# Decay rows spread on the chip from one row, the triangle compared from them, and the start's loads and projections reordered

### Which function is being tuned?

```python
def step(carry, qkv):                       # 512 steps, 16 heads of 32; GAMMA = 0.99
    S_K, C_QV, G = carry
    q_t, k_t, v_t = qkv
    C_prev = GAMMA * C_QV
    k_C = jnp.einsum('bhk,bhkv->bhv', k_t, C_prev)
    G = GAMMA * G + k_t[..., :, None] * k_C[..., None, :]
    S_K = GAMMA * S_K + k_t[..., :, None] * k_t[..., None, :]
    C_QV = C_prev + q_t[..., :, None] * v_t[..., None, :]
    S_C = jnp.einsum('bhij,bhjv->bhiv', S_K, C_QV)
    return (S_K, C_QV, G), jnp.einsum('bhk,bhkv->bhv', q_t, S_C - G)

# x is (16, 512, 128) float32; _tlin(x, w, s) = (x @ w.T) * s, hidden width 512
x = x + _layernorm(attn(_layernorm(x)))     # q, k, v = x @ Wq, x @ Wk, x @ Wv; out @ Wo
h = silu(_tlin(n, w1)) * _tlin(n, w2)       # n = _layernorm(x)
h = gelu(_tlin(h, h1)); h = gelu(_tlin(h, h2))
x = x + _layernorm(_tlin(h, w3))
```

### Which lines change?

The host no longer writes `kappa_row` and `tri` for all partitions. ScalarE's queue loads one row of 512 decays, TensorE multiplies a column of ones with it into PSUM, ScalarE copies that to `kappa_row`, and VectorE compares its first 128 columns with a value per partition, `below`, to get `tri`. The warm-up is thirteen products. The queue brings unit 1's x after the fourth weight piece, and the late table is `gain` alone. Unit 0's second k and v projection moves from slot -1 to slot 0, behind the first scores, and the first two q and k projections come ahead of the first k and v. Unit 1's norm, transposes and first three projection groups each start one slot later than before.

```diff
+FIRST_PROJ = (0, 0, 0, 1, 1, 1, 2, 2)
+FIRST_ORDER = [("qk", 0), ("qk", 1), ("kv", 0), ("kv", 1)]
+SECOND_LATER = {LN1: 2, XT: 2, PROJ: 2, PROJ + 1: 1, PROJ + 2: 1}
...
         if PROJ <= off < PROJ + 2 * NG:
-            return FIRST_SLOT + 2 + max(0, (off - PROJ) // 2 - 1)
-    if u == 1 and off in (LN1, XT, PROJ):
-        off += 1
+            return FIRST_SLOT + 2 + FIRST_PROJ[off - PROJ]
+    if u == 1:
+        off += SECOND_LATER.get(off, 0)
...
-    return sorted(out, key=lambda f: f[1] == "xt")
+    return sorted(out, key=lambda f: (f[1] == "xt", FIRST_ORDER.index(f[1:]) if f[0] == 0 and f[1:] in FIRST_ORDER else NG))
...
-WARM_START, WARM_XT, WARM_NORM = 16, 4, 7
+WARM_START, WARM_XT, WARM_NORM = 13, 4, 7
...
-TABLES = [("ident", P), ("kappa", NC), ("eps_t", NC), ("tri", P), ("kappa_row", T), ("gain", T)]
-FIRST_TABLES = P + 2 * NC + P + TU
+TABLES = [("ident", P), ("kappa", NC), ("eps_t", NC), ("below", 1), ("gain", T)]
+FIRST_TABLES = P + 2 * NC + 1
...
+def decay_rows():
+
+    return (DECAY ** -np.arange(T, dtype=np.float64)).reshape(1, T).astype(np.float32)
...
             sp.dma_start(raw[0][1], raw[0][0]).then_inc(s_raw[0], 16)
-            sp.dma_start(ident, tables[:, 0:P]).then_inc(s_ident, 16)
-            sp.dma_start(raw[1][1], raw[1][0]).then_inc(s_raw[1], 16)
-            sp.dma_start(table[:, P:FIRST_TABLES], tables[:, P:FIRST_TABLES]).then_inc(s_table, 16)
+            sp.dma_start(table[:, :FIRST_TABLES], tables[:, :FIRST_TABLES]).then_inc(s_table, 16)
+            for n in (1, 2, 3):
+                sp.dma_start(raw[n][1], raw[n][0]).then_inc(s_raw[n], 16)
             sp.dma_start(x_all[:, 1], x[:, 1]).then_inc(s_x1, 16)
-            for n in (2, 3):
-                sp.dma_start(raw[n][1], raw[n][0]).then_inc(s_raw[n], 16)
             sp.dma_start(table[:, FIRST_TABLES:], tables[:, FIRST_TABLES:]).then_inc(s_table2, 16)
...
+            def spread_decay():
+
+                mm(x_v, ones_row[:], decay_row[:], start=True, stop=True).then_inc(s_spread, 1)
...
             keep_warm(WARM_START)
-            pe.wait_ge(s_ident, 16)
+            pe.wait_ge(s_decay, 16)
+            spread_decay()
+            pe.wait_ge(s_table, 16)
...
+            act.dma_start(decay_row[:], decays).then_inc(s_decay, 16)
             high_half(0)
+            act.wait_ge(s_spread, 1)
+            fn(kappa_row, x_v, ACT.Copy).then_inc(s_decays, 1)
...
                 for norm in norms(slot):
-                    if slot != 0:
+                    if slot != 1:
                         moments(*norm)
...
                 if slot == 0:
+                    low_half(2)
                     low_half(3)
+                if slot == 1:
+                    moments(*norms(1)[0])
...
                 for f in fills(slot):
-                    if f[1] == "qk" and f[0]:
+                    if f[1] == "qk":
                         fill(*f)
...
-                    if (f[1] != "qk" or f[0] == 0) and f[0:2] != (U - 2, "h1"):
+                    if f[1] != "qk" and f[0:2] != (U - 2, "h1"):
                         fill(*f)
                     if f == (0, "xt", 0):
+                        dve.wait_ge(s_table, 16)
+                        dve.wait_ge(s_decays, 1)
+                        ts(tri, kappa_row[:, 0:P], below, None, ALU.is_ge).then_inc(s_tri, 1)
                         low_half(1)
-                    if f == (0, "qk", 0):
-                        moments(*norms(0)[0])
-                        low_half(2)
```

More of the change, by code:

```diff
@@ L124, in sums_up_to, with build @@
     return 2 * NG * b + min(max(k + 1 - NG, 0), 2 * NG)
-TABLES = [("ident", P), ("kappa", NC), ("eps_t", NC), ("tri", P), ("kappa_row", T), ("gain", T)]
-FIRST_TABLES = P + 2 * NC + P + TU
+TABLES = [("ident", P), ("kappa", NC), ("eps_t", NC), ("below", 1), ("gain", T)]
+FIRST_TABLES = P + 2 * NC + 1
 def constants():
     k = DECAY ** -np.arange(T, dtype=np.float64)
-    r, t = np.arange(P)[:, None], np.arange(P)[None, :]
     tok_kappa = k.reshape(NC, P).T
-    out = {"tri": (r <= t).astype(np.float64), "gain": np.broadcast_to(1.0 / k, (P, T)), "kappa_row": np.broadcast_to(k, (P, T)),
-           "kappa": tok_kappa, "eps_t": EPS * tok_kappa ** 4, "ident": np.eye(P)}
+    out = {"kappa": tok_kappa, "eps_t": EPS * tok_kappa ** 4, "ident": np.eye(P), "below": tok_kappa[:, 0] * DECAY ** 0.5,
+           "gain": np.broadcast_to(1.0 / k, (P, T))}
     return np.concatenate([out[n].reshape(P, w) for n, w in TABLES], 1).astype(np.float32)
-def build(nc, x, w_qk, w_kv, w_o, w_1, w_2, h_1, h_2, w_3, scales, f_3, tables, out):
+def decay_rows():
+    return (DECAY ** -np.arange(T, dtype=np.float64)).reshape(1, T).astype(np.float32)
+def build(nc, x, w_qk, w_kv, w_o, w_1, w_2, h_1, h_2, w_3, scales, f_3, tables, decays, out):
     with ExitStack() as ctx:
@@ L164, in build @@
             at += width
-        ident, kappa, eps_t, tri, kappa_row, gain = (view[n] for n, _ in TABLES)
+        ident, kappa, eps_t, below, gain = (view[n] for n, _ in TABLES)
+        decay_row, ones_row = sb("decay_row", [1, T]), sb("ones_row", [1, P])
+        kappa_row, tri = sb("kappa_row", [P, T])[:], sb("tri", [P, P])[:]
         low_top, flag, held = sb("low_top", [P, 2 + 2 * NM]), sb("flag", [1, 1]), sb("held", [P, 1])
@@ L199, in build @@
         f_2 = [b.rearrange("p (n t) -> p n t", n=2) for b in ps_f]
-        s_ident, s_table, s_scale, s_last = sem("ident_loaded"), sem("tables_loaded"), sem("scales_loaded"), sem("output_weights_loaded")
-        s_table2 = sem("late_tables_loaded")
+        s_table, s_scale, s_last = sem("tables_loaded"), sem("scales_loaded"), sem("output_weights_loaded")
+        s_table2 = sem("gains_loaded")
+        s_decay, s_spread, s_decays, s_tri = sem("decay_row_loaded"), sem("decays_spread"), sem("decays_copied"), sem("tri_made")
         s_hi, s_split = sem("weights_hi"), sem("weights_split")
@@ L734, in fill @@
                     if u == 0 and n == 0:
-                        dve.wait_ge(s_table, 16)
+                        dve.wait_ge(s_decays, 1)
                     dve.wait_ge(s_kt, NG * u + n + 1)
@@ L775, in _ @@
             nc.vector.memset(ones[:], 1.0)
+            nc.vector.memset(ones_row[:], 1.0)
             nc.vector.memset(warm[:], 0.0).then_inc(s_set, 1)
@@ L780, in _ @@
                 if slot == 0:
-                    dve.wait_ge(s_table, 16)
+                    dve.wait_ge(s_tri, 1)
                 i0, i1, i2 = (item(slot, lag) for lag in range(3))
                 for norm in norms(slot):
-                    if slot != 0:
+                    if slot != 1:
                         moments(*norm)
@@ L897 @@
         "f_3": np.broadcast_to(a["ffn_w3_s"][None, :], (P, D)),
-        "tables": constants(),
+        "tables": constants(), "decays": decay_rows(),
     }
```

### What did one profiled run look like?

One profiled execution on the slowest core, in us unless ns is written; L12 is line 12 of the kernel. 1 busy time (PEld: TensorE's weight loads), 2 busy tenths in 40 slices (PEclk: granted clock), 3 DMA queues, 4 the chain that ended last, 5 costly groups with the idle time before them and its releaser, 6 DMA issues.

```text
span 194.8 us, 8437 instructions; the slowest of 8 cores (190.6 to 194.8 us)
## 1 busy us (share of the span) xinstructions
PE 177.8 (91%) x3611; PEld 151.3 (78%) x3611; DVE 135.5 (70%) x417; ACT 104.3 (54%) x260; POOL 35.1 (18%) x71
## 2 busy tenths in 40 slices
PE   7969999999999897999999999999999999699950
PEld 2557888888898785789998878888888877399940
DVE  2665667897868989854796479746686897844553
ACT  3352575776666564675434634855236365369610
POOL 1032112144133330101022221211220102200110
PEclk9996999999999999999999999999999999999998
DMA  5870323144000000000000000000000000000011
GB/s 110 139 263 32 103 90 107 61 116 123 7 3 3 3 3 5 0 3 5 0 5 3 3 3 27 3 5 7 3 0 3 5 30 0 0 5 0 0 33 31
DMA packets 4839, 6.55 MB, mean 34 GB/s; under 512 B 576, under 2 KB 2752, under 8 KB 4800
## 3 DMA queue, kind: packets, MB, share of 16 engines
q1 hardware_dynamic: 4800, 5.98, 11.1%
HBM read 5.45 MB, written 0.52 MB: 31 GB/s over the span
## 4 chain that ended last, share of the span: by engine, by line
PE 70%; DVE 11%; ACT 5%; issue 5%; DMA 4%; SPq 1%; POOL 1%; POOLq 0%; DVEq 0%; ACTq 0%
PE ps L302 10%; PE ps L348 9%; PE ps L303 9%; PE ps L408 7%; PE ps L396 7%; PE ps L335 5%; PE ps L301 5%; DMA kkv<-w_qk 4%; PE ps L456 4%; PE ps L376 3%; PE ps L367 2%; PE ps L480 2%; PE ps L352 1%; PE ps L383 1%; PE ps L319 1%
## 5 line engine op out<-in xcount | busy, mean ns | idle before, releaser
L802 DVE TENSOR_TENSOR pm<-ps,table 128x512 f32<-128x512 f32 x32 | 22.1, 689 | 4.4 <-PE ps L408 3.5
L853 POOL TENSOR_TENSOR root<-ve,minus_half 128x2 f32<-128x2 f32 (+1 forms) x18 | 12.2, 678 | 66.0 <-DVE ve L699 43.4
L809 DVE TENSOR_TENSOR wt<-ps,table 128x512 f32<-128x512 f32 x32 | 21.8, 681 | 0.0
L348 PE MATMUL ps<-pm,kkv 128*32 128x128 f32 x512 | 21.1, 283 | 0.4 <-DVE pm L802 0.4
L874 POOL TENSOR_TENSOR kkv<-kkv,table 128x256 f32<-128x256 f32 x16 | 10.4, 653 | 51.1 <-ACT kkv L554 49.6
L617 ACT ACTIVATE pds<-ps 128x320 f32<-128x320 f32 (+1 forms) x32 | 13.5, 422 | 10.7 <-PE ps L352 6.6
L792 DVE TENSOR_TENSOR pds<-pds,table 128x128 f32<-128x128 f32 x32 | 9.5, 296 | 13.8 <-ACT pds L617 13.2
L554 ACT ACTIVATE kkv<-ps 128x512 f32<-128x512 f32 x16 | 9.6, 598 | 15.4 <-PE ps L303 15.4
L348 PEld LDWEIGHTS ps<-pm,kkv 128*32 128x32 f32 x512 | 12.3, 110 | 6.8 <-issue 6.0
L396 PE MATMUL ps<-qs,kt 32*128 32x128 f32 x256 | 16.9, 326 | 0.0
L302 PE MATMUL ps<-gel_lo,wh_hi 128*128 128x256 f32 x64 | 15.5, 286 | 0.5 <-DVE xt_lo L732 0.5
(11 more groups left out here) (124 smaller groups left out, 510.6 us busy)
## 6 DMA issues: line engine op xcount, KB each, us to landing
kkv<-w_qk SPq DMA_DIRECT2D x2, 256.0 KB, 6.0
kkv<-w_kv SPq DMA_DIRECT2D x2, 256.0 KB, 7.3
gel<-w SPq DMA_DIRECT2D x2, 256.0 KB, 9.0
pre<-h SPq DMA_DIRECT2D x2, 256.0 KB, 2.9
oe<-h SPq DMA_DIRECT2D x2, 256.0 KB, 3.1
x<-h SPq DMA_DIRECT2D x2, 256.0 KB, 2.8
out<-outt SPq DMA_DIRECT2D x4, 128.0 KB, 2.7
table<-tables SPq DMA_DIRECT2D x1, 384.0 KB, 9.5
```

Source lines behind the costliest of these rows:

```text
L348: m = mm(x_v[rows(h), cols(part)], kkv[:, b, g, cu, part, rows(h)], pm[:, n % 2, h, :], start=(c == 0 and part == 0), stop=True, skip_grou ...
L802: tt(pm[:, n % 2], a_v, lower, ALU.mult).then_inc(s_m, 1)
L809: tt(wt[:, n % 2], w_v, lower, ALU.mult).then_inc(s_wt, 1)
L853: tt(root[:, i, cs], ve[:, i, cs], minus_half[:, cs], ALU.pow).then_inc(s_root[name], 1)
```

### How long did it take before?

| what | value |
|---|---|
| time, median of 3 runs | 196.4 us (195.75 to 197.19) |
| profiled execution | 196.71 us, span of its slowest core 194.8 us |
| spans, cores 0 to 7 | 192.5, 194.8, 193.7, 194.2, 190.6, 194.5, 194.2, 192.1 us |
| granted clock, cores 0 to 7 | 0.988, 0.986, 0.983, 0.980, 0.998, 0.982, 0.979, 0.989 |
| PE busy on core 1 | 177.8 us (91%) |
| DVE, ACT, POOL busy on core 1 | 135.5 us (70%), 104.3 us (54%), 35.1 us (18%) |
| HBM read | 5.45 MB |

### What was predicted before the run?

TensorE was taken as almost never idle from 20 us until the tail, so only the start could change. Core 6, ending 0.6 us before core 1, limited the gain: 196.4 to 195.8 us, range 194.0 to 197.3.

### Did it help?

Slower: a run takes 2.3% more time than it did.

The kernel became slower: 201.44 us (median of 4 runs, 201.4 to 201.85) against 196.8 us (195.75 to 198.17) for the kernel before, a ratio of 1.0232 with a 95% interval of 1.018 to 1.0284. The profiled execution took 201.41 us, with a span of 199.6 us on core 1; the eight spans are 198.2, 199.6, 198.7, 196.6, 196.8, 199.2, 196.2 and 198.3 us. The earliest core now ends after the last one of the profiled execution before (194.8 us).

The account below looks back on a forecast made before the run.

Parts of the forecast that it names:

- The step that failed: Start on cores other than core 1: 0 to 0.5 us gained, some 0.2 us of it from unit 1's later norm.
- the premise that only the start could change: Whole kernel: past 20 us TensorE is almost never idle until the tail, so gains or losses can come only before.
- The case that was named for the other side: Start and slot 2: spread, its copy, unit 1's later x delay everything; idle slot 2 lowers clock; 197.8 us, over 1% slower 0.11.
- The gain on the slowest core: Core 1's start, late third piece: most of 1.7 us before the first update removed, about as much again at half clock.
- the sum: Slowest core's end: core 6 ended at 194.2 us, 0.6 us before core 1, so 196.4 falls to 195.8 us.
- That the other cores would hardly move in unit 0: Start of most cores: first projection 0.4 us later, won back by earlier scores and first mask; last half ready about 14.2 us.
- The spread: Start on TensorE: one spread product takes about as long as the three warm-up products it replaces.
- That the clock of the tail is untouched by the change: Tail, 170 to 180 us: core 6 ran at a clock of 0.88, and the change doesn't touch that.

### Why was the prediction wrong?

**The main cause.** 195.8 us was forecast, 0.6 us less than before; it came to 201.44 us. The change lets unit 1's first norm start one slot later, behind slot 1's mask on VectorE. The prediction counted this as a gain of 0.2 us. In fact it is a loss on every core: on core 6 `xn` was ready at 21.6 us instead of 16.0, TensorE waited 1.48 us for it and 0.50 us for the next mask behind it, and its busy time between 20 and 25 us fell from 5.00 to 3.02 us. With the norm alone put back, the changed kernel took 198.29 us instead of 201.44, so this one move makes 3.15 of the 4.6 us. With nothing but unit 1's norm, transposes and projections made late, the kernel before took 199.63 us instead of 196.8.

Of the 3.15 us, the delay itself is 1.3 us: from the first mask to the sixth, a core at full clock took 20.96 us with the late norm and 19.6 to 19.8 us with the norm put back. It is less than the 1.98 us of the two waits because 0.44 us of the second wait stays without the late norm, and the norm costs 0.3 us where it was. Two cores took 1.5 us more, as their clock fell. The rest came with lower clocks later, between 45 and 60 us and in the tail; how far these follow from the norm isn't shown.

**The step that failed** is the one that asked only what VectorE gets free when the norm leaves the start, and not when `xn` is next needed. With it fell the premise that only the start could change because TensorE is almost never idle past 20 us: the new wait lies behind 20 us. The norm is a chain of VectorE, GpSimd (0.69 us) and VectorE again, 3.4 us from its first instruction to its last on core 6. Before, it ran in VectorE's gaps between 10.5 and 16.0 us. Afterwards it stood in the one stretch where VectorE also makes the masks, and the in-order program put slot 2's mask behind it. The Trainium skill says, in "Trainium Architecture — The Big Picture", that each engine has its own instruction stream and that they meet only through semaphores; the trace shows what follows: the mask needed nothing of `xn`, and still started only after it, at 22.06 us against 20.67.

**The case that was named for the other side** was right in its second half only: a slot 2 without its projections, an idle TensorE and a falling clock. It was priced at 197.8 us, and slower by over 1% was given 11%. It came to 201.4 us. Its first half, that the later load of unit 1's x delays everything, didn't happen: with the norm put back, VectorE read this x at 13.3 to 14.5 us without a wait. What was left out of its price is the wait for `xn` itself, then what came after it: two cores lost their clock (0.88 and 0.90 between 20 and 25 us, 0.95 and 0.94 between 25 and 45 us), and in the tail, between 170 and 180 us, seven cores ran at 0.83 instead of three at 0.83 to 0.88. With seven products on zeros in the wait, no core lost its clock there, the delay stayed as it was (20.95 us from the first mask to the sixth), and the time was 200.20 us. So of the 4.6 us some 1.2 go back when TensorE doesn't idle in this wait, and not all of that need be the clock's, as the later stops differed too. How much of the wait a slot 2 with its projections would have hidden, no run shows.

**The gain on the slowest core was there.** The prediction said that core 1 would win back most of 1.7 us and about as much again for the half clock. Its first update came at 15.91 us at full clock instead of 16.67 us at half. But the trouble had been smaller than it counted: by slot 5 core 1 stood at 33.4 us before and the others at 30.8 to 31.3, some 2.4 us in all. In the changed kernel it was there at 33.2 us, though it had lost the 2 us of slot 2 as well. The room was smaller too: the sum took core 6, at 194.2 us, as the next core, 0.6 us below core 1, but core 5 ended at 194.5 us, 0.3 us below it. A slowest core that loses its own trouble gains nothing when all eight get a new one.

**That the other cores would hardly move in unit 0** was half right. The first projection was to come 0.4 us later, and did: at 9.02 us instead of 8.59 in the mean of the cores. But the pieces no longer decide when they are used: on core 6 ScalarE splits the third piece at 12.04 us, right after the copy of the first k and v, and had split it at 10.86 us before. Two q and k projections now come ahead of that copy, so the projection with the fourth piece starts 0.55 us later (14.83 against 14.28), where the prediction said as before.

**The spread** was taken as long as the three warm-up products that it replaces. It took 1.12 us, against some 0.65 us for three such products (four took 1.03 us and seven 1.68 us). With the loads and the spread alone the kernel took 197.82 us, 1.005 times before (1.0007 to 1.0093), about 1 us. In the profiled executions, whose ends lie 1.5 us apart in the mean of the cores, 0.3 us of it is there by slot 5, 0.5 us is lost between slots 12 and 31, and the rest in the tail.

**That the clock of the tail is untouched by the change** was wrong as well. Nothing in the tail was edited, but the granted clock in 170 to 180 us was below 1.00 on three cores before, on seven after, on two with the norm back and on five with the loads and spread alone. From the last mask to its end, a core of the changed kernel took 41.2 us at full clock and 42.5 to 43.4 us on the seven others; before it was 40.5 to 41.5 and 42.3 to 42.4. The Trainium skill says, in "TensorE: Matmul & The Clock Gate", section "Part 1: The HAM clock gate", that the gate follows how busy TensorE has been recently and doesn't start anew with the kernel; the traces agree in so far as the same waits cost some cores the clock and others not. Which cores it hits was not to be predicted, and how much of the tail's 1.2 us is chance is open.

### What carries over to other kernels?

Before a norm, a transpose or any preparation is moved later, look up when its result is consumed and add the whole chain of engines that makes it, then look at what stands behind it in the program of the engine that runs it. Work that sits in an engine's gaps costs little: the norm in the start cost nothing to be seen in the kernel before (4.1 to 4.2 us from the first mask to the second with it and without it, but for core 1) and 0.3 us in the changed one, and 1.6 us a slot later. When the metric is the slowest of eight cores, a repair of one core's trouble is worth at most its distance to the next core, 0.3 us in the profiled execution, and a new wait on all cores is paid whichever core is the slowest.

### What did the runs show of the hardware that was not expected?

**A stop of TensorE at a fixed place in its program.** Between 45 and 50 us most cores stop inside a group of products, with no releaser that the profile knows, for 0.25 to 1.91 us. The kernel before does it too, on six of eight cores, for 0.30 to 1.67 us. These are TensorE's rows of cores 1 and 7 of the changed kernel, one fence each:

```profile
49.27 0.38 PE L404 MATMUL ps<-qs,kt 32*128 32x128 f32 x2 [1.91 <-issue]
```

```profile
48.64 0.38 PE L404 MATMUL ps<-qs,kt 32*128 32x128 f32 x2 [1.07 <-issue]
```

It is the same instruction on all cores of a kernel that show it, at 47.3 to 49.9 us in the changed kernel and at 45.6 to 46.8 us before, while its length differs. With the zeros ahead of it, it sits a few instructions earlier in the same slot (core 3):

```profile
48.65 0.22 PE L391 MATMUL ps<-kkv,qdn 128*32 128x32 f32 x2 [1.37 <-issue]
```

So its place goes by the instructions ahead of it and not by time. The Trainium skill says, in "Runtime: NRT & Kernel Launch", section "Instruction fetch mechanics", that an engine's instruction memory is refilled in blocks by its own DMA, and that the cost of crossing a block is mostly hidden. The fixed place agrees with blocks, and so does the trace: it has single packets of 16 KB in a queue of the kind "instruction", and in ten stops of more than 1 us, in five of the kernels, such a packet came some 2.4 us before the stop's end. On core 1 of the changed kernel it came at about 46.9 us, behind a burst of loads in which the other queue took 78 to 94% of the DMA engines' time (44 to 46 us). So it looks as if these stops are refills that came late behind the loads, and up to 1.91 us of one isn't hidden here; no run took the loads away to show it. On cores 0 and 1, after stops of 1.61 and 1.91 us, the granted clock was 0.89 between 45 and 60 us; but with the loads and the spread alone a stop of 2.05 us left it at 1.00.

**A steady 1% on the 256-column products.** In every kernel with the changed loads the hidden layers' products (`hid_hi` by `wh_hi`) took 281 ns, and 277 to 278 ns in the kernel before, and slots 12 to 31 took 92.48 us instead of 91.96 on the mean of the cores. It doesn't come from the odd width of the table; its cause is open.
